# Two expert layers of an eight-core kernel: how a lead expert's weights, the b2 sum, the residual spill and the projection weights are scheduled

## The diff under test

- Lead weights of `ffn(0)` (half 1, k = 8) come in sixteen pieces of 1 MB: four at k = 1, then two at each of k = 2 to 7, interleaved with the other loads. Before, four pieces of 4 MB at k = 1, 3, 5, 7.
- `ffn(0)` spills `res` as soon as the attention row has been added (before normalisation ends), so `x1_d` holds the rows without the b2 term. `ffn(1)` spills nothing: `x1_d` already holds its rows.
- The b2 sum (a matmul of the combination weights with b2, and the addition to `res`) moves from ahead of the first tile to the combination, one tile ahead of it.
- The four 2 MB loads of the projection weights of the attention stage are issued behind the gathers of the combination, and the wait for them stands at the first projection.

```diff
@@ SyncE
+                if g == 0:
+                    for t in range(NT):
+                        sp.wait_ge(S["radd"], t + 1)
+                        sp.dma_start(out=x1_d[128 * t:128 * (t + 1), :],
+                                     in_=res[:, t * D:(t + 1) * D]).then_inc(S["spl"], 16)
                 sp.wait_ge(S["xsc"], 512 * (g + 1))
                 for k in range(NX - 1):
                     load(k)
-                for t in range(NT):
-                    sp.wait_ge(S["b2a"], 16 * g + t + 1)
-                    sp.dma_start(out=x1_d[128 * t:128 * (t + 1), :],
-                                 in_=res[:, t * D:(t + 1) * D]).then_inc(S["spl"], 16)
@@ TensorE: ahead of the tiles, and behind them
-                for t in range(NT):
-                    n = NT * g + t
-                    if t % 8 == 0:
-                        pe.wait_ge(S["rce"], 2 * g + t // 8 + 1)
-                    if n >= 2:
-                        pe.wait_ge(S["b2a"], n - 1)
-                    for m in range(2):
-                        i = pe.matmul(pb[2 * (t % 2) + m][:, :], cwT[0:8, t * 128:(t + 1) * 128],
-                                      b2_s[0:8, m * 512:(m + 1) * 512], start=True, stop=True)
-                    i.then_inc(S["b2m"], 1)
-                pe.wait_ge(S["b2a"], NT * (g + 1))
+                for m in range(2):
+                    pe.wait_ge(S["rce"], 2 * g + m + 1)
...
+                pe.wait_ge(S["hb"], 4 * NTI * (g + 1))
+                for t in range(NT):
+                    n = NT * g + t
+                    if n >= 2:
+                        pe.wait_ge(S["b2a"], n - 1)
+                    for m in range(2):
+                        i = pe.matmul(pb[2 * (t % 2) + m][:, :], cwT[0:8, t * 128:(t + 1) * 128],
+                                      b2_s[0:8, m * 512:(m + 1) * 512], start=True, stop=True)
+                    i.then_inc(S["b2m"], 1)
@@ TensorE: attention stage
                     if half == 0:
+                        if n == 0:
+                            pe.wait_ge(S["cw"], 64)
...
-            pe.wait_ge(S["cw"], 64)
@@ VectorE: combination
+                def bias2(t):
                     if t == 8:
                         v.wait_ge(S["rl1"], 16 * (g + 1))
+                    v.wait_ge(S["b2m"], NT * g + t + 1)
+                    for m in range(2):
+                        rt = res[:, t * D + m * 512:t * D + (m + 1) * 512]
+                        i = v.tensor_tensor(rt, rt, pb[2 * (t % 2) + m][:, :], ALU.add)
+                    i.then_inc(S["b2a"], 1)
+
+                bias2(0)
+                for t in range(NT):
+                    if t + 1 < NT:
+                        bias2(t + 1)
+                    v.wait_ge(S["b2a"], NT * g + t + 1)
                     v.wait_ge(S[f"ycg{t % 4}"], 32 * (4 * g + t // 4 + 1))
@@ GpSimd
+                def small_piece(m):
+                    pool.indirect_dma_start(
+                        out=(w1S, w2S)[m // 8][1][:, 2048 * (m % 8):2048 * (m % 8 + 1)], out_offset=None,
+                        in_=(w1l, w2l)[m // 8],
+                        in_offset=IndirectOffsetOnAxis(ap=widl[:, m % 8:m % 8 + 1], axis=0),
+                        bounds_check=bc_l, oob_is_err=False).then_inc(S[f"gw{m // 8 + 1}1"], 16)
...
                         weights(0, after[k])
+                    if k == 1:
+                        pool.wait_ge(S["spl"], 256)
+                        if g == 0:
+                            pool.wait_ge(S["rwl"], 1)
+                            small_piece(0)
+                            small_piece(1)
+                        else:
+                            whole(0, LEAD)
+                        bias(LEAD)
+                    elif g == 0 and k < LEAD and k > 0:
+                        small_piece(2 * k)
                     if k >= 1 and after[k - 1] is not None:
                         pool.wait_ge(S["ymm"], n)
                         weights(1, after[k - 1])
-                    if 1 <= k < LEAD:
-                        if k == 1:
-                            pool.wait_ge(S["spl"], 256 * (g + 1))
-                        if g == 0:
-                            if k % 2 == 1:
-                                m = k // 2
-                                piece(m // WP, LEAD, m % WP)
-                        elif k in (1, 4):
-                            whole(k // 4, LEAD)
-                        if k == 1:
-                            bias(LEAD)
+                    if g == 0 and k == 1:
+                        small_piece(2)
+                        small_piece(3)
+                    elif g == 0 and k < LEAD and k > 0:
+                        small_piece(2 * k + 1)
+                    elif g == 1 and k == 4:
+                        whole(1, LEAD)
...
-                if g == 0:
-                    pool.wait_ge(S["ymm"], NTI)
-                    pool.wait_ge(S["cwc"], 128)
-                    for i, wt in enumerate((wq_s, wk_s, wv_s, wo_s)):
-                        pool.dma_start(...).then_inc(S["cw"], 16)
                 for t in range(NT):
                     (gathers of the combination)
                 if g == 0:
+                    pool.wait_ge(S["ymm"], NTI)
+                    pool.wait_ge(S["cwc"], 128)
+                    for i, wt in enumerate((wq_s, wk_s, wv_s, wo_s)):
+                        pool.dma_start(...).then_inc(S["cw"], 16)
                     barrier(pool, 1)
```

More of the change, by code:

```diff
@@ L130, in build_nc @@
         widx = sb("widx", (128, 40), U32)
+        widl = sb("widl", (128, 8), U32)
         widp = sb("widp", (128, WP * 40), U32)
@@ L143, in build_nc @@
         w2v = w2r_d.rearrange("r (i d) -> (r i) d", i=WP)
+        w1l = w1r_d.rearrange("r (i d) -> (r i) d", i=8)
+        w2l = w2r_d.rearrange("r (i d) -> (r i) d", i=8)
         resb = res.bitcast(BF16)
@@ L166, in loads @@
         def loads(g, k):
-            n = NA + 1 if half_of[k] == 0 else NTI - NA
-            m = place[k] + (2 if half_of[k] == 0 else 1)
-            return 16 * WP * m if g == 0 else 16 * (WP * n + m)
+            if half_of[k] == 0:
+                m = place[k] + 2
+                return 16 * WP * m if g == 0 else 16 * (WP * (NA + 1) + m)
+            return 16 * (8 + WP * place[k]) if g == 0 else 16 * (8 + WP * (NTI - NA - 1) + place[k] + 1)
         def biases(g, k):
@@ L303, in build_nc @@
             "wc1", "wc2", "ldg", "ldk", "gst", "gsd", "grs", "gxl", "gtp", "gev0", "gev1", "glm", "vlg", "voh", "vmm", "vix",
-            "rz", "rexp", "rmask", "rmm", "rte", "rpos", "rcw", "rct", "rce", "b2m", "b2a", "spl", "xsc",
+            "rz", "rexp", "rmask", "rmm", "rte", "rwl", "rpos", "rcw", "rct", "rce", "b2m", "b2a", "radd", "spl", "xsc",
             "gw10", "gw11", "gw20", "gw21", "gb0", "gb1", "xld0", "xld1", "xld2", "xld3", "xld4", "xld5", "xtp", "xte",
@@ L1069, in ffn @@
             def ffn(g):
-                added = {}
                 def addrow(t):
@@ L1075, in addrow @@
                         i = v.tensor_tensor(r, r, pb[2 + h][:, :], ALU.add)
-                    i.then_inc(S["dv"], d.up())
-                    added[t] = d.n
+                    i.then_inc(S["radd"], 1)
                 def stats(t):
@@ L1088, in stats @@
                             addrow(t + 1)
-                        v.wait_ge(S["dv"], added[t])
+                        v.wait_ge(S["radd"], t + 1)
                     for m in range(2):
@@ L1261, in ffn @@
                 v.tensor_copy(posu[:, :], posf[:, :]).then_inc(S["rpos"], 1)
+                if g == 0:
+                    for m in range(8):
+                        i = v.tensor_scalar(widl[:, m:m + 1], wf[:, NA:NA + 1], 8.0, float(m), ALU.mult, ALU.add)
+                    i.then_inc(S["rwl"], 1)
                 v.tensor_tensor(ET(gex), ET(goh1), overE(pr1), ALU.mult)
@@ L1266, in ffn @@
                 v.tensor_tensor(gcw[:, :], gex[:, :], gz[:, :], ALU.add).then_inc(S["rcw"], 1)
[L1267 to L1273, removed]
                 def turned(k):
@@ L1534, in _ @@
             pool.reg_mov(bc_p, 1024 * WP - 1)
+            bc_l = nc.gpsimd.alloc_register("bcl")
+            pool.reg_mov(bc_l, 8191)
             bc_w = nc.gpsimd.alloc_register("bcw")
@@ L1636, in ffn @@
                 pool.wait_ge(S["yst1"], 16 * (NTI - NEV) * (g + 1))
-                if g == 0:
-                    pool.wait_ge(S["ymm"], NTI)
-                    pool.wait_ge(S["cwc"], 128)
-                    for i, wt in enumerate((wq_s, wk_s, wv_s, wo_s)):
-                        pool.dma_start(out=wt.rearrange("p (c d) -> p c d", c=8),
-                                       in_=wc_d[D * i:D * (i + 1), :].rearrange("(c p) d -> p c d", p=128)
-                                       ).then_inc(S["cw"], 16)
                 for t in range(NT):
@@ L1652, in ffn @@
                 if g == 0:
+                    pool.wait_ge(S["ymm"], NTI)
+                    pool.wait_ge(S["cwc"], 128)
+                    for i, wt in enumerate((wq_s, wk_s, wv_s, wo_s)):
```

(3 more changed lines are left out.)

## The computation

```python
# layernorm before each block; the last two blocks work on the result of the first two
x = x + attn_a(ln(x))      # softmax over an axis of length 1: every token gets the sum of the values
x = x + ffn(ln(x))         # g = 0 in the kernel
x = x + attn_b(ln(x))      # projections, short convolution, gated delta rule, Wo
x = x + ffn(ln(x))         # g = 1, same weights

def ffn(xm):               # 8 experts, top 2, D = 1024, H = 2048
    p, i = top_k(softmax(xm @ Wg), 2)
    for e in range(8):
        ye = relu(xs @ W1[e] + b1[e]) @ W2[e] + b2[e]
    return sum over the two experts of p * ye
```

## Baseline

| what | value |
|---|---|
| time, median of 3 runs | 2790.73 us (2768.96 to 2791.17) |
| profiled execution: its time, and the span of its slowest core (core 0) | 2789.64 us, 2788.1 us |
| spans of the other cores | 2622.9 to 2692.8 us |
| PE, VectorE, ScalarE, GpSimd busy | 74%, 36%, 24%, 28% |
| chain that ended last | PE 60%, DMA 17%, DVE 8%, issue 5%, ACT 4% |
| DMA share and GB/s, 100 to 125 us | 0.11, 19 |
| DMA share and GB/s, 125 to 150 us | 1.00, 158 |
| DMA share and GB/s, 200 to 225 us | 0.89, 311 |
| DMA share and GB/s, 1020 to 1070 us | 0.91, 361 |

### Its profile

One profiled execution on the slowest core, in us unless ns is written; L12 is line 12 of the kernel. 1 busy time (PEld: TensorE's weight loads), 2 busy tenths in 40 slices (PEclk: granted clock), 3 DMA queues, 4 the chain that ended last, 5 costly groups with the idle time before them and its releaser, 6 DMA issues.

```text
span 2788.1 us, 40544 instructions; the slowest of 8 cores (2622.9 to 2788.1 us)
## 1 busy us (share of the span) xinstructions
PE 2053.3 (74%) x14211; PEld 1292.2 (46%) x14358; DVE 996.2 (36%) x1931; ACT 670.6 (24%) x1278; POOL 775.7 (28%) x1050
## 2 busy tenths in 40 slices
PE   0326897975599701897999999975348999999950
PEld 0203443532244301786888888863214455554420
DVE  3641221211122144354555555542632222222215
ACT  3401111111011102453454555441401111111100
POOL 0052322322132234342343434321042111121104
PEclk9557999988799855998999999996559999999985
DMA  9596548589824195999878786601663315151539
GB/s 250 123 246 184 101 104 163 113 175 176 172 72 170 58 345 142 121 140 137 124 122 129 122 130 110 127 31 55 238 256 118 110 57 182 58 189 50 197 128 361
DMA packets 141793, 410.19 MB, mean 147 GB/s; under 512 B 54800, under 2 KB 54928, under 8 KB 135584
## 3 DMA queue, kind: packets, MB, share of 16 engines
q0 software_dynamic: 88832, 242.52, 43.6%
q1 hardware_dynamic: 52768, 165.08, 17.6%
HBM read 1364.09 MB, written 185.34 MB: 556 GB/s over the span
## 4 chain that ended last, share of the span: by engine, by line
PE 60%; DMA 17%; DVE 8%; issue 5%; ACT 4%; another core or an unknown queue 3%; POOL 1%; DVEq 0%; SPq 0%; ACTq 0%; POOLq 0%
PE pb L505 19%; PE pb L533 17%; PE pb L772 4%; PE pb L573 4%; DMA w1A<-ys_d,posu 4%; DMA res<-w2r,widp 3%; PE pb L791 2%; PE pbt L754 2%; DMA Crtile<-x_d 2%; DMA w1A<-w1bfd,widx 2%; PE pbt L519 2%; DMA w1A<-w1r,widp 2%; DMA res<-x 2%; DVE res L1272 1%
## 5 line engine op out<-in xcount | busy, mean ns | idle before, releaser
L505 PE MATMUL pb<-w1A,xall 128*128 128x512 bf16 x1612 | 381.1, 393 | 98.0 <-DMA w1A<-w1r,widp 55.4
L1300 DVE TENSOR_TENSOR xall<-pb,b1rep 128x512 bf16<-128x512 f32 x312 | 215.7, 692 | 518.5 <-PE pb L505 478.0
L533 PE MATMUL pb<-w2A,xall 128*128 128x512 bf16 x1628 | 374.0, 385 | 25.9 <-DMA w2A<-w2bfd,widx 13.8
L505 PEld LDWEIGHTS pb<-w1A,xall 128*128 128x128 bf16 x1664 | 165.1, 101 | 295.1 <-issue 122.9
L884 ACT COPY xall<-pb 128x512 f32<-128x512 f32 x78 | 45.6, 585 | 925.8 <-PE pb L533 730.6
L533 PEld LDWEIGHTS pb<-w2A,xall 128*128 128x128 bf16 x1664 | 162.5, 99 | 215.6 <-issue 36.1
L1289 DVE COPY xall<-pb 128x512 f32<-128x512 f32 x78 | 53.9, 691 | 566.3 <-PE pb L533 566.3
L890 ACT ACTIVATE xall<-pbt 128x1024 bf16<-128x1024 bf16 x156 | 151.4, 1021 | 365.8 <-PE pbt L519 365.8
L533 PE MATMUL pb<-res,xall 128*128 128x512 bf16 x816 | 190.0, 389 | 44.7 <-DMA res<-w2r,widp 43.5
L505 PE MATMUL pb<-res,xall 128*128 128x512 bf16 x806 | 185.3, 385 | 21.4 <-DMA res<-w1r,widp 20.0
L533 PEld LDWEIGHTS pb<-res,xall 128*128 128x128 bf16 x832 | 82.0, 100 | 141.6 <-issue 53.7
(11 more groups left out here) (294 smaller groups left out, 3515.8 us busy)
## 6 DMA issues: line engine op xcount, KB each, us to landing
ys_d<-xall SPq DMA_DIRECT2D x78, 512.0 KB
w1bfd<-w1r POOLq DMA_DIRECT2D x64, 512.0 KB, 8.5
w2bfd<-w2r POOLq DMA_DIRECT2D x64, 512.0 KB, 12.4
x_d<-res SPq DMA_DIRECT2D x48, 512.0 KB, 6.6
xall<-xs_d SPq DMA_DIRECT2D x78, 256.0 KB, 5.0
res<-x_d SPq DMA_DIRECT2D x4, 4096.0 KB, 15.0
xs_d<-w1A SPq DMA_DIRECT2D x1, 9984.0 KB, 69.6
res<-x SPq DMA_DIRECT2D x8, 1024.0 KB, 29.9
```

What stands on the lines that cost most here:

```text
L505: i = pe.matmul(pb[q][:, :], xT[k % 2][:, c * 128:(c + 1) * 128], w1[:, c * HF + 512 * q:c * HF + 512 * (q + 1)], start=(c == 0), stop=(c ...
L533: i = pe.matmul(pb[4 + m][:, :], hT[:, c * 128:(c + 1) * 128], w2[:, c * D + m * 512:c * D + (m + 1) * 512], start=(c == 0), stop=(c == 15))
L1300: v.tensor_tensor(hb[:, hs], pb[q][:, :], b1rep[half_of[k]][:, hs], ALU.add).then_inc(S["hb"], 1)
```

## Measured

New time over old: 0.9862, so faster.

The changed kernel took 2747.19 us (median of 4 runs, 2739.23 to 2749.59), the kernel before 2790.95 us beside it (2768.96 to 2803.48): ratio 0.9862, 95% interval 0.9819 to 0.9905. Measured a second time, the same pair gave 2738.16 and 2786.5 us (medians of 4 and 6), ratio 0.9825 (0.9766 to 0.9883).

A forecast was written before the change was run, and what follows sets the result against it. The prediction took order in one DMA queue, not bandwidth, to set the time where the change acts. Terms -12 - 20 - 5 - 8 + 6 + 11 - 22 + 4 = -46 us gave 2745 us, range 2705 to 2785.

The forecast's parts named there:

- order in one queue sets the time: Where the change acts, the order in one DMA queue, not its bandwidth, was said to set the time.
- -37 us: First expert layer up to its last tile: -12 early weight waits, -20 wait at 428 us, -5 spill moved earlier.
- -22 + 6 us: First layer's combination: -22 from a shorter wait for gathered rows, +6 lost to the b2 additions.
- +4 us: Attention stage: projection weights land about when the first projection wants them; 4 us given back.
- -8 + 11 us: Last stage: -8 from the missing spill shortening the wait at 2112 us, +11 lost to the b2 additions.
- half of 26 us of early waits: First expert layer: 1 MB lead pieces take about half of TensorE's early weight waits, some 12 us.
- the earlier spill: First expert layer: the 8 MB spill moves from after the scatter to idle time at 100 to 125 us, perhaps 5 us.
- the 35.7 us at 428 us: First expert layer: wait read as the last lead piece, issued only at k = 7; small pieces save 20 us.
- 6 us in the first layer and 11 us in the last: Combinations: b2 additions, 22 us of VectorE time per layer, cost 6 us in the first layer, 11 in the last.
- the b2 sum gained nothing where it stood: Ahead of the first tile: removing the b2 sum gains nothing; it ended at 190 us, the scatter held 18.9 us longer.
- The missing spill of the last stage: Last stage: without the spill the wait at 2112 us shortens by about 8 us.

The follow-up runs named there:

- two other variants on the same chip: Changed kernel with the first layer's spill back behind the scatter and first row loads: 2749.94 us; changed kernel without the b2 term: 2748.82 us.

## Review

### Why the prediction was right

2745 us was predicted and 2747.2 us measured. The direction and the idea, that order in one queue sets the time, were right; that the sum came out within 2 us was luck, because its errors cancelled. Up to the last tile of the first layer the prediction had -37 us and core 0 gained 25.8; from there to the attention stage it had -22 + 6 us and core 0 gained 17.1; in the attention stage it had +4 us and core 0 lost 2.7; in the last stage it had -8 + 11 us and core 0 gained 2.0.

**The main cause** is the order of transfers in GpSimd's one queue, in two places where large transfers stood ahead of small or urgent ones: 25.6 and 17.1 us of the 42.2 us between core 0's two traces. Put back, either order brings its waits back. Together the two reversals explain 15 to 16 us of the first figure and all of the second in the traces. In whole time they explain less: with large pieces and late spill together the kernel was 14 us slower, with the projection weights first 7 to 8 us slower than two other variants on the same chip, out of 44 to 48 us. The rest is open.

- *Around the first combination.* Predicted: with the projection weights behind the gathered rows the wait for rows shrinks by 22 us, and 4 us come back later. Shown: with the weights put ahead of the gathers again and nothing else altered, the stretch from the last tile to the attention stage took 111.8 us on core 0, against 91.6 and 87.5 us in two traces of the changed kernel, and 108.7 us in the kernel before. (That traced execution was 8 to 12 us longer on core 0 than three others of the same kernel, so 20 to 24 us may be too much.) The wait for the first rows shrank more than predicted (43.6 to 12.4 us), but the combination behind it grew from 65.1 to 79.2 us, most likely because its gathers and stores, which before had partly landed during the wait, now set its pace; the DMA engines are at a share of 1.00 from 949 to 1027 us (0.93 over the combination of before), and no run isolated this. The weights are not waited for: the last lands at 1044 us (issued at 1009.5, 34.9 us to landing), the first projection starts at 1065.7 us. What comes back is 1.6 us from the first load of the attention stage to the first projection on core 0 (5 us as a mean of all cores), not 4 us.
- *Ahead of tile 8.* Predicted: half of 26 us of early waits, 12 us, and 5 us from the earlier spill. The 26 us were times from issue to landing; TensorE had idled 11.24 and 4.67 us of them, and 30.1 us for weights in all tiles ahead of tile 8. Measured: 25.6 us on core 0, while that idle time fell to 4.8 us (10.4 us in a second trace) and most layers ran at full clock again. With large pieces put back alone the stalls of the tiles 3, 5 and 7 returned and tile 8 began 8 to 12 us later; with the spill put back alone its start was not told from the scatter on core 0 and was 4 to 7 us later as a mean of all cores; with both, 10 to 12 us later on core 0, still 16.6 us ahead of the kernel before. That remainder (6.0 us as a mean of all cores) was not isolated: the kernel was not run with the b2 sum put back ahead of the tiles, which is the one part of the change left there, and how far core 0's stalls vary from one execution to the next with large pieces was not measured. The small pieces also made a stall of their own, 5 to 8.5 us at layer 2 of tile 1 in most traces, since two of them are issued just ahead of its load.

The Trainium skill, in "DMA: Bandwidth & Descriptors", section "Two DMAs through the same engine are not ordered", says that within one queue of one DMA engine descriptors start in order, though they overlap. The trace agrees with the order: before, a load of tile 3 issued at 257.4 us, behind a 4 MB piece issued at 250.1 us, took 16.39 us to land, while the DMA engines ran at 182 GB/s. The load itself moved next to nothing, for the share fell to 0.02 as soon as the piece was done: what TensorE waited for was its place in the queue.

**The step that failed: the 35.7 us at 428 us was not the lead expert's last piece.** The prediction took 20 us from it. The lead expert's last piece was issued at 369.1 us, and layer 2 of tile 8, which needs it, began at 389.0 us without a wait. The load issued at 428 us is that of layer 2 of tile 12, for the next expert of the same half, which small lead pieces do not touch. The 35.70 us in the chain was also the time from issue to landing, mostly hidden: TensorE idled 10.99 us. It idled 6.48 and 8.49 us in two traces of the changed kernel, and 1.79 to 11.56 us in kernels that differ only in parts that do not touch this load. So the term was worth 4 us at most, not told from scatter, and the tiles from tile 8 on gained nothing in all (595.2 to 596.4 us). The early waits and the spill, valued at 17 us together, brought 25.6 us, which made up for less than half of it; the rest was made up by the terms that follow.

**The b2 sum costs nothing in the combination.** The prediction took 6 us in the first layer and 11 us in the last, adding 22 us of VectorE work to a stretch with little idle time. With the b2 matmuls and additions left out, core 0 needed 89.1 us from the last tile to the attention stage (91.6 and 87.5 us with them) and 73.1 us from the last tile to the end (72.7 and 73.4 us with them). VectorE's wait for rows in the last stage was 26.1 us without the additions and 7.9 us with them: they moved into it. The prediction counted the wait ahead of the first row as unavailable and took what was left for too small; the wait between rows grows when VectorE has less to do, so it is room too. That the b2 sum gained nothing where it stood, ahead of the tiles, is half borne out: without it the first tile began 1.4 us earlier on core 0 (4.2 us in a second trace), and what its removal did to the stalls behind is part of the open remainder.

**The missing spill of the last stage** was given 8 us, from a wait of 13.61 us at 2112 us. That too was from issue to landing: TensorE idled 7.16 us, so 8 us was more than its whole length. After the change that wait is gone, but one of 7.59 us for `w2A` stands nearby. The tiles of that stage took 641.5 us where they took 644.9 us: 3.4 us. In seven traces of kernels without this spill they took 638.9 to 647.4 us, so the gain is not told from scatter, and no run isolated it.

Of all this only core 0's time counts. The other seven cores gained as well: as a mean 29 us on the chip where both kernels ran side by side (2686.0 to 2656.8 us). The two traces alone seem to say that they gained nothing (2664.6 to 2663.6 us), with a loss of 14.5 us in the attention stage (862.6 to 877.1 us) that eats up the gains ahead of tile 8 and around the combination. But the traced execution of the kernel before is faster on these cores than all 13 others of it (2678.4 to 2699.6 us), so this loss may be the mark of one execution, and nothing is built on it.

### What to carry to other kernels

Where one queue carries prefetches and ready loads together, cut the prefetch into pieces small enough that a load behind one does not outlast its slack, do not issue even small ones just ahead of a load that is soon needed, and put whatever the next stage alone needs behind what this stage waits for. Read the piece of a transfer in a chain of waits as issue to landing, and take the gain from the idle time of the engine that waits; and find out which tile a load belongs to before valuing it. In a stretch that transfers bind, extra work on the consuming engine can be free also where it falls between pieces: 22 us of it cost nothing here. And before explaining a difference between two traces, ask how far the same stretch differs between executions of one kernel.

### What the hardware showed that was not expected

Most short stalls cost 1.3 to 3.0 us beyond themselves, and not more for being longer. In the traces of these kernels, core 0, layers of 32 matmuls took 8.40 to 10.02 us behind stalls of 2.25 to 11.56 us, in place of 7.07 us: 8.60 us behind 2.25 us, 10.02 us behind 4.23 us, 9.40 us behind 11.24 us. The granted clock over sixteen of these layers was 0.70 to 0.84 of full speed; over the next layer it was 1.00 again in the two places of the kernel before where it was read (283.9 and 321.6 us). Some stalls cost nothing more: behind one of 3.56 us (before, at 430.8 us) the layer took 7.07 us at a clock of 1.00, and so it did behind one of 1.79 us. From the length of a stall alone the loss could not be told.

One traced execution can mislead about the cores that do not set the time: the mean of the other seven in the trace of the kernel before was 14 us below the lowest of 13 further executions of the same kernel, while core 0's span of 2788.1 us lay in the middle of theirs (2769.5 to 2804.7 us).
